# Token stage of an audio tower with 8 experts: tiles of 128 consecutive tokens, one joint inverse, routing in two counted halves, a new order on every engine

**Profiler page.** How to read it: one execution, slowest core, us unless ns; L and a number is a source line. 1 busy time by engine, 2 the same in 40 slices (tenths; PEclk the granted TensorE clock), 3 DMA queues, 4 the chain that set the end, 5 groups by cost and what they waited for, 6 DMA issues and landing times. The chain is left out here.

```text
span 1092.1 us, 19101 instructions
## 1 busy us (share of the span) xinstructions
PE 932.0 (85%) x5742; PEld 782.8 (72%) x5742; DVE 824.2 (75%) x2076; ACT 620.2 (57%) x1150; POOL 511.5 (47%) x462
## 2 busy tenths in 40 slices
PE   6787878778855407999999999999999999999994
PEld 4455555555544406998998998998998899899893
DVE  2689989989997636777778778778678678778762
ACT  2777777787775304555556555556555555456451
POOL 0003432342343434557457557457457557557424
PEclk9889898999887557999999999999999999999998
DMA  9223443443311326446556556556555556556413
GB/s 290 82 87 102 125 108 101 129 116 101 101 30 41 46 54 242 122 126 204 131 124 185 151 120 163 174 120 154 177 127 145 161 152 145 145 168 144 131 26 38
DMA packets 72695, 138.98 MB, mean 127 GB/s; under 512 B 11949, under 2 KB 63790, under 8 KB 68682
## 3 DMA queue, kind: packets, MB, share of 16 engines
q0 software_dynamic: 31136, 98.34, 34.0%
q1 hardware_dynamic: 41514, 40.08, 13.2%
HBM read 110.52 MB, written 27.86 MB: 127 GB/s over the span
## 5 line engine op out<-in xcount | busy, mean ns | idle before, releaser
L1089 ACT ACTIVATE hid<-hp,b 128x512 f32<-128x512 f32 (+1 forms) x248 | 158.8, 640 | 302.3 <-PE hp L1124 295.9
L1136 PE MATMUL acc<-whi,hhi 128*128 128x256 f32 x880 | 245.8, 279 | 0.0
L1136 PE MATMUL acc<-whi,hlo 128*128 128x256 f32 x880 | 245.8, 279 | 0.0
L1136 PE MATMUL acc<-wlo,hhi 128*128 128x256 f32 x880 | 245.3, 279 | 0.0
L1220 DVE CAST hhi<-hid 128x512 fp32r<-128x512 f32 (+1 forms) x248 | 107.1, 432 | 148.0 <-ACT hid L1089 147.2
L1051 POOL DMA_INDIRECT out_rows<-yout,dest x110 | 180.0, 1637 | 63.8 <-issue 51.6
L1124 PE MATMUL hp<-xhi,whi 128*128 128x512 f32 (+1 forms) x496 | 187.8, 379 | 10.0 <-DVE xlo L1167 7.7
L1124 PE MATMUL hp<-xlo,whi 128*128 128x512 f32 (+1 forms) x496 | 183.8, 371 | 0.0
L1124 PE MATMUL hp<-xhi,wlo 128*128 128x512 f32 (+1 forms) x496 | 183.6, 370 | 0.0
L1065 ACT ACTIVATE whi<-raw 128x512 fp32r<-128x512 f32 x248 | 154.7, 626 | 32.5 <-DMA raw<-in_ew,idx 32.5
L1136 PEld LDWEIGHTS acc<-wlo,hhi 128*128 128x128 f32 x880 | 165.3, 188 | 9.0
(11 more groups left out here) (187 smaller groups left out, 1449.9 us busy)
## 6 DMA issues: line engine op xcount, KB each, us to landing
xin<-in_x SPq DMA_DIRECT2D x32, 512.0 KB, 5.6
xin<-in_x SPq DMA_DIRECT2D x32, 256.0 KB, 5.8
token_rows<-xs SPq DMA_DIRECT2D x16, 259.0 KB, 2.6
out_rows<-h SPq DMA_DIRECT2D x16, 256.0 KB, 3.6
token_rows<-xs SPq DMA_DIRECT2D x32, 64.8 KB, 2.4
out_rows<-h SPq DMA_DIRECT2D x32, 64.0 KB, 3.7
xg<-token_rows,tid POOLq DMA_INDIRECT x110, 2.9
out_rows<-yout,dest POOLq DMA_INDIRECT x110, 4.0
```

The costliest lines, as they stand in the source:

```text
L1089: act.activation(hid[:, c % 2, 0:j.r * P], hp[c % 2][:, 0:j.r * P], ACT.Relu, bias=b1[:, j.s, c:c + 1]).then_inc(hid_done, 1)
L1136: last = pe.matmul(acc_of(j, r), h_[:, c % 4, r * P:(r + 1) * P], w_[:, j.s, at:at + C], start=c == 0 and n == 0 and r % 2 == 0, stop=c == ...
```

**Timings so far.**

| what | value |
|---|---|
| time, median of 3 runs | 1091.09 us |
| profiled execution, its own time | 1094.29 us |
| span of the profile | 1092.1 us |
| TensorE (PE) busy | 932.0 us, 85% |
| VectorE (DVE) busy | 824.2 us, 75% |
| ScalarE (ACT) busy | 620.2 us, 57% |
| GpSimd (POOL) busy | 511.5 us, 47% |
| mean granted TensorE clock | 0.931 of full speed |

**Task.**

```python
h = _L0_tok_ref(x, L0_tok_h0)                    # 32 x 192 x 256
h = h + attn(_layernorm(h), Wk, Wr, Wo, time_decay, time_first)
h = h + ffn(_layernorm(h), router_w, router_b, W1, b1, W2, b2)

# attn: k = x Wk, r = v = x Wr; out = sigmoid(r) * y; result = out Wo
def step(carry, kv_t):
    a, b, pp = carry
    ww = u + kt
    q = jnp.maximum(pp, ww)
    e1, e2 = jnp.exp(pp - q), jnp.exp(ww - q)
    y = (e1 * a + e2 * vt) / (e1 * b + e2)
    ww2 = pp + w
    q2 = jnp.maximum(ww2, kt)
    e1b, e2b = jnp.exp(ww2 - q2), jnp.exp(kt - q2)
    return ((e1b * a + e2b * vt, e1b * b + e2b, q2), y)

# ffn
logits = x @ router_w + router_b
topk_scores, topk_idx = jax.lax.top_k(logits, 2)
gates = softmax(topk_scores)
out = sum over the two experts e of gate_e * (relu(x W1[e] + b1[e]) W2[e] + b2[e])
```

**Modification.** A tile of h is now 128 consecutive tokens of the pair (before: the first 128 of either sequence, and a third tile of both rests). The pair's rows go out in one transfer and not in three, the outputs of the transposes are contiguous, and the three thirds of the filter are six half tiles in pairs. The quotient and the sigmoid had an inverse each, taken by one Ln and one Exp over both; now their logarithms are added, one Exp gives the joint inverse, and one product replaces two. The routing is split into the choice (16 steps, p3) and the placing (9 steps, p4), with a semaphore each. The first normalisation and its transposes move from p1 to p0, the scans of the maximum and of b from p2 to p1, and the projection and the second statistics from p3 to p2, while the scan of a stays in p2. The loads of x are issued first in a round.

The store on SyncE, and then the new bodies of ScalarE, TensorE (with the filter) and VectorE. What they replace stands in the kernel above; most waits are left out.

```diff
     def put(q, dst, src, done):
-        seq = dst[bass.ds(q.at(PAIR_TOK), PAIR_TOK), :].rearrange("(b t) c -> b t c", b=2)
-        sp.dma_start(seq[:, 0:P, :].rearrange("b t c -> t b c"), src[:, q.s, 0:2, :]).then_inc(done[q.s], 16)
-        for b in range(2):
-            sp.dma_start(seq[b, P:T, :], src[b * REST:(b + 1) * REST, q.s, 2, :]).then_inc(done[q.s], 16)
+        sp.dma_start(dst[bass.ds(q.at(PAIR_TOK), PAIR_TOK), :].rearrange("(t p) c -> p t c", p=P), src[:, q.s]).then_inc(done[q.s], 16)
...
         if p0:
...
             act.activation(h[:, bass.ds(p0.at(3), 3), :], conv_ps[:, 0:3 * C].rearrange("p (t c) -> p t c", c=C),
                            ACT.Copy).then_inc(h_taken, 1)
...
         if p4:
...
             act.activation(ed[:, :], dm[:, :], ACT.Exp).then_inc(gate_exp, 1)
         if p1:
             kr(0)
...
         if p3:
...
             for t in range(3):
                 act.activation(xs[:, p3.s, t, 0:C], h1[:, p3.s, t, :], ACT.Identity,
                                bias=nb2[:, t:t + 1], scale=rs2[:, t:t + 1]).then_inc(xn2_ready, 1)
         if p1:
...
+            kr(1)
+        if p2:
...
+            act.activation(inv[:, :, :], lsum[:, :, :], ACT.Exp, scale=-1.0).then_inc(inv_ready, 1)
         if p3:
...
             for k in range(HC):
...
                 act.activation(x2T[:, k, :], x2_ps[k], ACT.Copy).then_inc(t2T_taken, 1)
...
+        if p0:
+            root(p0, ln1, N_LN1, 6, mv1[:, :, 1], lv1, rs1, rstd1)
+        if p1:
+            kr(2)
+            kr(3)
+        if p0:
...
+            for t in range(3):
+                act.activation(xn[:, t, :], tile_of_h(p0, t), ACT.Identity,
+                               bias=nb1[:, t:t + 1], scale=rs1[:, t:t + 1]).then_inc(xn_ready, 1)
+        if p1:
...
+            act.activation(er[:, :, :], v[:, p1.s, :, 1:TP], ACT.Exp, scale=-1.0).then_inc(er_ready, 1)
...
+            for n, (sign, bias) in enumerate(((1.0, nw), (-1.0, w))):
+                for k in range(HC):
+                    a = slice(2 * k, 2 * k + 2)
+                    act.activation(dist[:, n, a, :], dl[:, a, :], ACT.Relu, bias=bias[:, k:k + 1], scale=sign).then_inc(clamped, 1)
...
+            act.activation(es[:, :, :, 1:TP], dist[:, :, :, :], ACT.Exp, scale=-1.0).then_inc(exps, 1)
+            for k in range(HC):
+                a = slice(2 * k, 2 * k + 2)
+                act.activation(ey[:, a, :], dl[:, a, :], ACT.Exp, bias=u[:, k:k + 1]).then_inc(exps, 1)
...
+            act.activation(lner[:, :, :], er[:, :, :], ACT.Ln).then_inc(inv_ready, 1)
+        if p0:
...
+            for k in range(HC):
...
+                act.activation(xnT[:, k, :], kr_ps[k][:, 0:PAIR_TOK], ACT.Copy).then_inc(t1_taken, 1)
+        if p1:
...
+            act.activation(lnd[:, :, :], den[:, :, :], ACT.Ln).then_inc(inv_ready, 1)
+        if p2:
+            root(p2, ln2, N_LN2, 7, mv2[:, :, 1], lv2, rs2, rstd2)
...
+    def parts(b):
+        low, high = ([(filt[:, s, o:o + REST], s) for s in HALVES[o // REST]] for o in (0, REST))
+        return low, high, [(filt_rest[:, s, :], K_FIRST + s) for s in range(K_REST)]
+    def conv(q):
...
+        thirds = [(b, part) for b in range(2) for part in parts(b)]
+        for t in range(3):
             for n in range(HALF_N):
...
+                for half, (b, part) in enumerate(thirds[2 * t:2 * t + 2]):
+                    if n < len(part):
+                        weights, block = part[n]
+                        last = pe.matmul(conv_ps[half * REST:(half + 1) * REST, t * C:(t + 1) * C], weights, xin[:, q.s, b, block, :],
+                                         start=n == 0, stop=n == len(part) - 1)
         last.then_inc(conv_done, 1)
...
     def body(p0, p1, p2, p3, p4):
         if p0:
...
+            conv(p0)
         if p1:
             if p1.first():
...
+            kr(p1, 0)
         if p4:
             ranks(p4)
         if p1:
...
+            kr(p1, 1)
+            kr(p1, 2)
         if p3:
...
             for k in range(HC):
...
+                transposes(xs[:, p3.s], x2_ps[k], t2T_done, k)
+        if p1:
+            kr(p1, 3)
         if p3:
...
             for t in range(3):
                 for k in range(HC):
                     last = pe.matmul(cnt_ps[:, t * E:(t + 1) * E], x2T[:, k, t * P:(t + 1) * P], rws[:, k, :],
                                      start=k == 0, stop=k == HC - 1)
             last.then_inc(lg_done, 1)
+        if p2:
+            project(p2)
+        if p0:
...
+            for k in range(HC):
+                transposes(xn, kr_ps[k], t1_done, k)
```

```diff
     def body(p0, p1, p2, p3, p4):
...
+        if p4:
...
+            dve.tensor_tensor(place[:, :, :], rank_ps.rearrange("p (t e) -> p t e", e=E), over_t(ends[:, :]), ALU.add).then_inc(placing, 1)
+        if p3:
+            shift(p3, mv2, rs2, nb2, rstd2, xn2_ready, ln2)
         if p0:
...
+            one_statistic(tile_of_h(p0, 0), st1, ln1, 0)
+        if p2:
...
+            dve.tensor_tensor(flat(e2sv[:, :, :]), flat(e2s), flat(v[:, p2.s]), ALU.mult).then_inc(state, 1)
+        if p4:
...
+            dve.tensor_tensor(ends[:, :], tot_ps, ends[:, :], ALU.add).then_inc(placing, 1)
+            dve.tensor_scalar(tok[:, :], tok[:, :], float(PAIR_TOK), None, ALU.add).then_inc(tok_next, 1)
+        if p2:
...
+            dve.tensor_tensor_scan(flat(sa[:, :, :]), flat(e1s), flat(e2sv[:, :, :]), 0.0, ALU.mult, ALU.add).then_inc(state, 1)
+        if p0:
+            one_statistic(tile_of_h(p0, 1), st1, ln1, 1)
+            one_statistic(tile_of_h(p0, 2), st1, ln1, 2)
+            one_mean(p0, st1, mv1, ln1, N_LN1, 0, 0)
+        if p2:
...
+            dve.tensor_tensor(num[:, :, :], t2[:, :, :], sa[:, :, 0:T], ALU.add).then_inc(state, 1)
+        if p0:
+            one_mean(p0, st1, mv1, ln1, N_LN1, 0, 1)
+            one_mean(p0, st1, mv1, ln1, N_LN1, 0, 2)
+        if p2:
...
+            dve.tensor_tensor(flat(oT[:, :, :]), flat(num[:, :, :]), flat(inv[:, :, :]), ALU.mult).then_inc(o_ready, 1)
         if p0:
             shift(p0, mv1, rs1, nb1, rstd1, xn_ready, ln1)
...
+        if p1:
...
+            dve.tensor_tensor_scan(flat(pp[:, :, :]), flat(wseq[:, :, :]), flat(kpad[:, p1.s]), NEG, ALU.add, ALU.max).then_inc(diffs, 1)
+        if p4:
...
+            dve.tensor_tensor(pl2[:, :, :], place[:, :, :], oh2[:, :, :], ALU.mult).then_inc(placing, 1)
+        if p3:
...
+            dve.tensor_tensor(lg[:, :, :], lg_ps, over_t(rbs[:, :]), ALU.add).then_inc(choice, 1)
+        if p1:
...
+            dve.tensor_tensor(dl[:, :, :], kpad[:, p1.s, :, 1:TP], pp[:, :, 0:T], ALU.subtract).then_inc(diffs, 1)
+        if p3:
...
+            dve.tensor_reduce(m1[:, :], lg[:, :, :], AX.X, ALU.max).then_inc(choice, 1)
+        if p4:
...
+            dve.tensor_scalar(ed1[:, :], ed[:, :], 1.0, None, ALU.add).then_inc(placing, 1)
+            dve.tensor_tensor(pl1[:, :, :], place[:, :, :], oh1[:, :, :], ALU.mult).then_inc(placing, 1)
+        if p3:
...
+            dve.tensor_tensor(eq[:, :, :], lg[:, :, :], over_e(m1[:, :]), ALU.is_equal).then_inc(choice, 1)
+        if p4:
...
+            dve.reciprocal(xs[:, p4.s, :, C], ed1[:, :]).then_inc(placing, 1)
+        if p1:
...
+            dve.tensor_scalar(flat(er[:, :, :]), flat(er[:, :, :]), EMAX, 1.0, ALU.min, ALU.add).then_inc(state, 1)
+        if p3:
...
+            dve.scalar_tensor_tensor(out=cand[:, :, :], in0=eq[:, :, :], scalar=-float(E), in1=over_t(eid[:, :]),
+                                     op0=ALU.mult, op1=ALU.add).then_inc(choice, 1)
+        if p2:
...
+            dve.tensor_tensor(h1[:, p2.s], wo_ps[:, 0:3 * C].rearrange("p (t c) -> p t c", c=C),
+                              h[:, bass.ds(p2.at(3), 3), :], ALU.add).then_inc(ln2, 1)
+        if p4:
...
+            dve.tensor_tensor(xs[:, p4.s, :, C + 1], ed[:, :], xs[:, p4.s, :, C], ALU.mult).then_inc(placing, 1)
+        if p3:
...
+            dve.tensor_reduce(i1[:, :], cand[:, :, :], AX.X, ALU.min).then_inc(choice, 1)
+        if p2:
...
+            one_statistic(h1[:, p2.s, 0, :], st2, ln2, 0)
+        if p3:
...
+            dve.tensor_tensor(oh1[:, :, :], cand[:, :, :], over_e(i1[:, :]), ALU.is_equal).then_inc(choice, 1)
+        if p2:
+            one_statistic(h1[:, p2.s, 1, :], st2, ln2, 1)
+        if p3:
...
+            dve.scalar_tensor_tensor(out=lg2[:, :, :], in0=oh1[:, :, :], scalar=-3e38, in1=lg[:, :, :],
+                                     op0=ALU.mult, op1=ALU.add).then_inc(choice, 1)
+        if p2:
+            one_statistic(h1[:, p2.s, 2, :], st2, ln2, 2)
+        if p4:
...
+                dve.tensor_reduce(slots[:, p4.s, 0:3], pl1[:, :, :], AX.X, ALU.add).then_inc(placing, 1)
+        if p3:
...
+            dve.tensor_reduce(m2[:, :], lg2[:, :, :], AX.X, ALU.max).then_inc(choice, 1)
+        if p4:
...
+                dve.tensor_reduce(slots[:, p4.s, 3:6], pl2[:, :, :], AX.X, ALU.add).then_inc(placing, 1)
+        if p2:
+            one_mean(p2, st2, mv2, ln2, N_LN2, 1, 0)
```

(99 more changed lines are left out.)

291 lines of the change are left out of this document (103 added, 188 removed).

**Outcome.** The edit saved 2.9% of the run time.

The changed kernel takes 1060.78 us (median of 4 runs, 1059.05 to 1065.29), the kernel before 1091.02 us (4 runs, 1090.43 to 1093.85). The ratio is 0.9711, with a 95% interval of 0.9689 to 0.9732: faster by 2.9%.

A forecast was written before the change was run, and what follows sets the result against it. The prediction took VectorE to set the pace in the filled token stage, with TensorE's expert stage untouched. Savings of 23 us in rounds and 14 in the drain, 37 off 1091, gave about 1055 us, range 1037 to 1080.

The forecast's parts named there:

- VectorE sets the pace: Filled token stage, 94 to 305 us: VectorE busy 191.7 of 211 us, ahead of TensorE (169.8) and ScalarE (162.6).
- Dealing out the routing steps, taken at 0.9 us a round: VectorE's 25 routing steps, 0.17 us each undisturbed, should cost 0.9 us a round less between long operations and each other's chains.
- Idle time of VectorE, 1.0 us a round off: Of VectorE's 1.9 us idle a round, 0.9 is the statistics' wait for h; other work ahead takes 1.0 us off.
- "The arithmetic hardly counts", 0.2 us: On VectorE, products of 0.95 and twice 0.57 us become a sum and product of about 0.96 each: 0.2 us less a round.
- Rounds, 23 us: Token stage: 2.1 us less a round, over eleven full rounds, saves 23 us.
- The drain, 78 to 64 us: Last copy of h to last slots: normalisation, projection and scans' first half a round earlier save 14 us.
- The way in which it could have been slower, 2.5 us of waits a round around the projection and the logits: Extra VectorE waits over 16 rounds cost 40 us, drain returns 14: 1117 us; chance of slower by over 0.3%: 0.10.

**Why the prediction was right.**

The prediction was 1055 us (1037 to 1080), and 1060.78 us were measured. The main cause of the gain is the new order of VectorE's work in a full round, 18.5 us for 21.1. Without it nothing is gained: the layout of the tiles alone gave a ratio of 0.9999, and layout and joint inverse together, in the old order and with the sum of the logarithms behind the numerator, 1.0211. With the new order and layout but two inverses a round took 19.8 us and the kernel 0.9899 of the time before; with the joint inverse in the new order it took 18.5 us and, on the same chip, 0.9724. The largest single part of it in VectorE's work are the routing's 16 choice steps, small operations of at most 128 x 24 elements, most of which read the result of the one before: dealt out between others they took 1.5 us a round, where they had taken 2.6.

**VectorE sets the pace: right.** The prediction read it from VectorE's 191.7 busy us of 211, and it holds after the change: 176.4 of 185 us. Cutting 0.6 us a round of TensorE's work, with the layout alone, changed nothing in the old order.

**Dealing out the routing steps, taken at 0.9 us a round: right in kind, too small.** Counted from start to start, the 25 routing steps fell from 3.6 to 2.3 us a round, and the six means between them by another 0.3; VectorE's busy time fell by 1.5 us. Dependent steps start 0.21 us apart, others 0.08. The estimate had only the mean, 0.17 us a step, from the end of the stage, where thirteen steps in a chain start 0.21 us apart and most of the others 0.07 to 0.12. A changed kernel with its 16 choice steps in one run took 20.1 us a round, 1.6 more, and kept 0.6% of the 2.9%. That is more than the dealing out gained, as the kernel before had these steps by ones and twos between others and not in a run. The Trainium skill, "VectorE: DVE Perf Modes", Rules for kernel authors, advises for chained operations to lower their count and not to mind the semaphores. The kernel with the run and the one without have the same count and differ by 1.6 us a round, so the count alone doesn't give the price; the measurement decides. The Trainium skill, "VectorE: DVE Perf Modes", The DRAIN you can't avoid, says that a next operation that isn't held starts earlier, and the 0.08 us agree with that.

**Idle time of VectorE, 1.0 us a round off: right in size, only in part for its reason.** It fell from 1.9 to 0.9 us, and the wait for h, 0.9 us of it, to 0.2. The prediction expected this of the order. But with the new order and two inverses the idle time was 2.0 us, and 0.6 of it the wait for h: it is the sum of the logarithms, at the end of a round, that fills the place.

**"The arithmetic hardly counts", 0.2 us: right for VectorE's work, wrong as a verdict on the joint inverse.** VectorE works 17.6 us a round with it and 17.75 us without it. Still the kernel with two inverses in the new order needs 19.8 us a round and 1082 us, because the sum fills a place where VectorE would wait, and a second product delays the projection. Among rounds in which TensorE's projection was equally fast this is 0.8 to 1.0 us; the rest comes from more rounds with a slow projection, 4.3 to 4.5 us for 2.8. The joint inverse in the old order, with its sum behind the numerator, made ScalarE stand 2.4 us for the sum and rounds 2.2 us longer; 0.4 to 0.9 us of that stand in rounds in which TensorE's matmuls of the keys ran at the full clock, the rest only came in rounds in which they ran slower. So the prediction priced an operation by its length without looking at what waits on either side of it. That the forecast was still close owes something to luck: the joint inverse gave more than it was priced at, and the drain less.

**Rounds, 23 us: close.** Ten full rounds gave 26, and the filling of the pipeline 1.

**The drain, 78 to 64 us: the mis-sized term.** It went to 71 us, from the last copy of h to the last slots, the places in the lists. The prediction counted the stages that come a round earlier and not what the drain's rounds, being short, run into: the copy of the last token numbers waits 6.8 us for the list writes of the pair two before, and the wait for the last logits grew from 5.5 to 7.5 us. The wait for the list writes isn't the floor either. With buffers of its own the copy waited no more and the slots came 4.6 us sooner, but GpSimd issues six list writes a pair, there 1.26 us apart, and issued its last one 78 us after the last copy of h with the wait and without it; the write then landed 13.2 us later, where it had been 8.8, and the kernel's time was no different (a ratio of 0.969 for 0.971).

**The way in which it could have been slower, 2.5 us of waits a round around the projection and the logits: not met.** VectorE waited 0.3 us a round for the projection, 0.2 for the ranks and not at all for the logits.

The forecast sum was 37 us: 23 for the rounds and 14 for the drain. The spans of the two traces differ by 33.6 us: 26 and 1 from the rounds, 7 from the drain, less 1 on the way from the last slots to the first expert, while the expert stage kept its 673.5 us. The medians differ by 30.2 us; the traced execution of the kernel before took 3.2 us more than its median.

**What to carry to other kernels.**

On the engine that sets the pace, count start-to-start distances and not only lengths: here a step that waits for its neighbour's result took 0.21 us, and 0.08 where independent work stood between. Compare with the order that the kernel had, and not with one that it never had: against a run the dealing out looks like 1.6 us, against the kernel before the same steps gained 1.1. Price an operation with its place; the same addition was worth 0.8 to 1.0 us a round where the engine would have waited, and cost time where another engine waited for it. Look at single rounds before a mean is explained: a difference can sit in the rounds in which TensorE's clock was lower. And before a drain is called shorter, look at the queue that runs at its end, here GpSimd's list writes and their landing, since a wait removed ahead of it can be given back there.

**What the runs showed of the hardware.**

A dependent VectorE operation of 128 x 24 elements starts 0.21 us after the one it reads from, an independent one 0.08 us after its neighbour, though each line shows about 0.17 us.

List writes of 128 numbers from GpSimd are issued 1.26 us apart at the end of the stage and land late: 3.3 to 11.5 us from issue to landing, with a median of 5.3, in the trace of the changed kernel. Where twelve followed each other without a pause, the seventh landed 6.0 us after its issue and the twelfth 13.2. The Trainium skill, "DMA: Bandwidth & Descriptors", Anatomy of one DMA, gives about 2.0 us of fixed cost for a transfer on this path, most of it for the confirmation that the data has landed; the shortest here took 3.3 us, and the median is more than twice the 2.0, so for these writes the measurement decides.

The mean granted TensorE clock was 0.91 in the full rounds of the kernel before, 0.82 in those of 23.3 us, 0.73 in the drain after the change, and 0.99 in the expert stage. The same eight matmuls of the keys took 2.7 us at the full clock and 4.3 us at a mean of 0.61. What made it fall no run here shows.
